# Halved first group, shifted past-state and weight steps, and a by-token state product in an AdaLN block

## The diff under test

The first group of past tiles is loaded by two transfers and goes through statistics, rstd, normalisation, transpose and modulation in two halves of two tiles. The correction of the key/value bias moves from POOL to DVE and ACT takes over small bias columns from DVE. The first six weight units run one slot later, and so do most of their transposes. The state addition of past tile t moves from slot t+1 to slot t+2. For own tiles the four state matmuls in the heads-on-partitions layout become two matmuls with tokens on partitions, accumulated after the transpose back; the unpadded state needs no zeroing. The gain columns move to later slots, and the second layernorm's negative mean and shift go to DVE and POOL. The warm-up matmuls read a tile of ones and number 20 where they were 16.

```diff
-SCALE_IN, DIVIDE_IN, ROUND_IN, FINISH_IN = ({k + lag: [k] for k in range(FC)} for lag in range(-1, 3))
+SCALE_IN, DIVIDE_IN, ROUND_IN, FINISH_IN = ({k + lag: [k] for k in range(FC)} for lag in range(0, 4))
...
-WEIGHT_JOBS_IN = {4: [("gu", 0, 0, 0)], 5: [("gu", 0, 1, 0), ("gu", 0, 0, 1)], 6: [("gu", 0, 1, 1)], 7: [("gu", 1, 0, 0)],
-                  8: [("gu", 1, 1, 0)], 9: [("gu", 1, 0, 1), ("gu", 1, 1, 1)], 11: [("wd", 0)], 13: [("wd", 1)], 14: [("wd", 2)]}
+WEIGHT_JOBS_IN = {5: [("gu", 0, 0, 0)], 6: [("gu", 0, 1, 0), ("gu", 0, 0, 1)], 7: [("gu", 0, 1, 1)], 8: [("gu", 1, 0, 0)],
+                  9: [("gu", 1, 1, 0)], 10: [("gu", 1, 0, 1), ("gu", 1, 1, 1)], 11: [("wd", 0)], 13: [("wd", 1)], 14: [("wd", 2)]}
...
-WARM_UP, KEEP_WARM = 16, {"mod": 2, "xT1": 3}
+WARM_UP, KEEP_WARM = 20, {"mod": 2, "xT": 3}
...
-        state = sb("state", [P, 2, SETS, RG, RW])
+        state = sb("state", [P, 2, DC, HPC, VE])
...
-            load_x(0)
+            for half in range(2):
+                two = slice(2 * half, 2 * half + 2)
+                sp.dma_start(x_past[:, two, :], x_tiles[0][:, two, :]).then_inc((in_first, in_x[0])[half], 16)
...
+                nc.gpsimd.memset(numT_sb[:, 0, :], 1.0).then_inc(W["warm_ready"], 1)
+                pool.wait_ge(W["warm_ready"], 1)
...
-                nc.gpsimd.memset(state[:].rearrange("p a j r e -> p (a j r e)"), 0.0).then_inc(S["padded"], 1)
...
-            def biases_low():
-                pool.wait_ge(W["kvbH_ready"], 1)
-                pool.wait_ge(W["consts"], 7)
-                nc.gpsimd.tensor_tensor(kvb_rest[:], brow[:], kvbH[:], ALU.subtract).then_inc(W["kvb_step"], 1)
-                pool.wait_ge(W["kvb_step"], 1)
-                nc.gpsimd.tensor_scalar(brow[:], kvbH[:], ident[0:2, 0:1], None, ALU.mult).then_inc(W["kvb_step"], 1)
-                nc.gpsimd.tensor_scalar(kvb_rest[:], kvb_rest[:], ident[0:2, 1:2], None, ALU.mult).then_inc(W["kvb_step"], 1)
-                pool.wait_ge(W["kvb_step"], 3)
-                nc.gpsimd.tensor_tensor(kvb_parts[:], kvb_rest[:], brow[:], ALU.add).then_inc(W["kvb_parts_ready"], 1)
+            def first_rstd(half):
+                two = slice(2 * half, 2 * half + 2)
+                pool.wait_ge(of_half("ve_ready", half), 1)
+                nc.gpsimd.tensor_tensor(rstd[:, 0, two], var_eps[:, 0, two], mhalf[:, 0:2], ALU.pow).then_inc(of_half("rstd_ready", half), 1)
...
-            front_rstd(0)
-            biases_low()
+            first_rstd(0)
+            first_rstd(1)
...
+            def biases():
+
+                nc.scalar.activation(bqk1[:], bqk, ACT.Copy, bias=1.0)
+                nc.scalar.activation(bqkn[:], bqk, ACT.Copy, scale=-1.0).then_inc(W["bqk_ready"], 1)
+                nc.scalar.activation(vext[:, :, :, :, DH:VE].rearrange("p a t h e -> p (a t) (h e)"),
+                                     flag.unsqueeze(1).broadcast_to([P, 2 * GT, HEADS]), ACT.Copy).then_inc(W["onecol_ready"], 1)
...
+            def first_modulate(half):
+                cols = slice(2 * half * P, 2 * half * P + 2 * P)
+                act.wait_ge(of_half("xT_ready", half), 1)
+                act.wait_ge(W["mod_ready"], 1)
+                nc.scalar.activation(hT[:, 0, 0, cols], work("front", 0, "xT0", half)[:, 0:2 * P], ACT.Identity,
+                                     scale=mod_f[:, 2:3], bias=mod_f[:, 0:1]).then_inc(of_half("hT_ready", half), 1)
...
-                if k == 0:
+                if t in (0, 2):
+                    pe.wait_ge(of_half("hT_ready", t // 2), DC)
+                elif k == 0:
...
+            def first_front(ch, half):
+                b = take(BANK[("front", 0, f"xT{ch}", half)], (of_half("hT_ready", half), DC))
+                if half == 0:
+                    pe.wait_ge(W["consts"], 7)
+                for k in range(2):
+                    pe.wait_ge(S["xn_ready"], 2 * half + k + 1)
+                    last = nc.tensor.transpose(b[:, k * P:(k + 1) * P], xn[:, 2 * half + k, ch * P:(ch + 1) * P], ident[:])
+                last.then_inc(of_half("xT_ready", half), 1)
...
-                pe.wait_ge(S["state_ready"], u + 1)
...
-                for j in range(SETS):
-                    nc.tensor.matmul(numT[:, j, :], state[:, u % 2, j].rearrange("p r e -> p (r e)"),
-                                     phiT[:, par, j * RG // HPC, k * P:(k + 1) * P],
...
-                                            start=False, stop=(at == HEADS - 1), skip_group_check=True)
+                                            start=True, stop=True)
...
-                    last = nc.tensor.transpose(b[:, j * P:(j + 1) * P], numT_sb[:, j, :], ident[:])
+                    nc.tensor.matmul(b[:, j * P:(j + 1) * P], numT_sb[:, j, :], ident[:], is_transpose=True,
+                                     start=(j == 0), stop=False, skip_group_check=True)
+                pe.wait_ge(S["state_ready"], u + 1)
+                for ch in range(DC):
+                    last = nc.tensor.matmul(numer[:, HPC * ch:HPC * (ch + 1), 0:VE], phi_of(t)[:, ch, :],
+                                            state[:, u % 2, ch].rearrange("p h e -> p (h e)"),
+                                            start=False, stop=(ch == DC - 1), skip_group_check=True)
                 last.then_inc(S["numer_ready"], 1)
...
+                if t >= PAST:
+
+                    pe.wait_ge(S["state_ready"], t - PAST + 1)
...
+                if s == 0:
+                    for ch in range(DC):
+                        first_front(ch, 1)
...
-                if 1 <= s < TILES:
+                if 2 <= s <= PAST:
+                    add_state(s - 2)
+                if PAST <= s < TILES:
                     add_state(s - 1)
...
+            def biases_low():
+                dve.wait_ge(W["kvbH_ready"], 1)
+                dve.wait_ge(W["consts"], 7)
+                nc.vector.tensor_tensor(kvb_rest[:], brow[:], kvbH[:], ALU.subtract).then_inc(W["kvb_step"], 1)
+                dve.wait_ge(W["kvb_step"], 1)
+                nc.vector.tensor_scalar(brow[:], kvbH[:], ident[0:2, 0:1], None, ALU.mult).then_inc(W["kvb_step"], 1)
+
+            def bias_parts():
+                dve.wait_ge(W["kvb_step"], 2)
+                nc.vector.scalar_tensor_tensor(out=kvb_parts[:], in0=kvb_rest[:], scalar=ident[0:2, 1:2], in1=brow[:],
+                                               op0=ALU.mult, op1=ALU.add).then_inc(W["kvb_parts_ready"], 1)
...
+            def first_norm(half):
+                dve.wait_ge(of_half("rstd_ready", half), 1)
+                for k in range(2 * half, 2 * half + 2):
                     nc.vector.tensor_scalar(xn[:, k, :], x_of(k), mv[:, 0, k, 0:1], rstd[:, 0, k:k + 1], ALU.subtract,
                                             ALU.mult).then_inc(S["xn_ready"], 1)
...
-                    of_chunk = state[:, u % 2].rearrange("p (c j) r e -> p c (j r) e", c=DC)
                     for ch in range(DC):
-                        last = nc.vector.tensor_tensor(of_chunk[:, ch, :, 0:VE], state_sum[:, ch],
+                        last = nc.vector.tensor_tensor(state[:, u % 2, ch], state_sum[:, ch],
                                                        headmask.unsqueeze(2).broadcast_to([P, HPC, VE]), ALU.mult)
                     last.then_inc(S["state_ready"], 1)
                 if is_own(s - 2):
...
-            biases()
-            stats(0)
-            first_norm()
+            first_stats(0)
+            first_stats(1)
+            biases_low()
+            first_norm(0)
+            bias_parts()
+            first_norm(1)
             modulation()
-            first_modulate()
+            first_modulate(0)
             stats(1)
+            first_modulate(1)
```

More of the change, by code:

```diff
@@ L105, in work_banks @@
     bank, turn = {}, 0
-    start = [("mod",), ("front", 0, "xT0"), ("front", 0, "xT1"), ("bias",)]
-    late = {3: [("gain",)], 4: [("rows", 0)], 5: [("rows", 1)]}
+    start = [("mod",), ("front", 0, "xT0", 0), ("front", 0, "xT1", 0), ("bias",), ("front", 0, "xT0", 1), ("front", 0, "xT1", 1)]
+    late = {4: [("rows", 0)], 5: [("rows", 1)], 6: [("gain",)]}
     order = {-1: start}
@@ L184, in adaln_block @@
         bnst1, mv1 = sb("bnst1", [P, 2, 6]), sb("mv1", [P, 2, 2])
-        var_eps1 = sb("var_eps1", [P, 2])
+        var_eps1, nmean1 = sb("var_eps1", [P, 2]), sb("nmean1", [P, 2])
         x_past = phiT[:].rearrange("p a c n -> p (a c n)")[:, 0:PAST * D].rearrange("p (t d) -> p t d", d=D)
@@ L203, in adaln_block @@
         ga_row = sb("ga_row", [P, D], stack=prep)
-        gains = sb("gains", [P, DC], stack=prep)
+        gains, gcol = sb("gains", [P, DC], stack=prep), sb("gcol", [P, 2, DC], stack=prep)
         qv, qa = (sb(n, [P, 2, 2 * D], stack=prep) for n in ("qv", "qa"))
@@ L241, in adaln_block @@
         in_mod = [sem(f"in_mod{j}") for j in range(2)]
-        names = """consts zeroed silu_ready bqk_ready onecol_ready mod_full mod_ready kvb_ready
```

(84 more changed lines are left out.)

14 lines of the change are left out of this document (1 added, 13 removed).

## The program it belongs to

```python
h = layernorm(x) * (1 + ca) + sa
q, k, v = phi(h @ Wq.T + bq), phi(h @ Wk.T + bk), h @ Wv.T + bv   # phi = elu + 1, 16 heads of 16
kv_prefix = cumsum(k outer v)      # causal linear attention over 2048 tokens
out = (q @ kv_prefix) / (q . cumsum(k) + 1e-6)
x = x + ga * (merge(out) @ Wo.T + bo)
h = layernorm(x) * (1 + cb) + sb
# every fp4_linear quantises both operands in blocks of 16 to the FP4 grid
x = x + gb * fp4_linear(silu(fp4_linear(h, w_gate)) * fp4_linear(h, w_up), w_down)
```

## The kernel as it stood

| what | value |
|---|---|
| time, median of 3 runs | 195.42 us |
| time of the profiled execution | 194.89 us |
| its span, slowest core (core 5) | 193.1 us |
| spans of the eight cores | 188.1 to 193.1 us |
| PE busy | 172.0 us (89%) |
| DVE busy | 140.1 us (73%) |
| POOL busy | 113.3 us (59%) |
| ACT busy | 101.3 us (52%) |
| PE busy from 90 to 120 us | 28.62 of 30 us |
| PE busy from 20 to 40 us | 18.02 of 20 us |

### Profiler output for the unedited kernel

One profiled execution on the slowest core, in us unless ns is written; L12 is line 12 of the kernel. 1 busy time (PEld: TensorE's weight loads), 2 busy tenths in 40 slices (PEclk: granted clock), 3 DMA queues, 4 the chain that ended last, 5 costly groups with the idle time before them and its releaser, 6 DMA issues.

```text
span 193.1 us, 3469 instructions; the slowest of 8 cores (188.1 to 193.1 us)
## 1 busy us (share of the span) xinstructions
PE 172.0 (89%) x1197; PEld 130.8 (68%) x1197; DVE 140.1 (73%) x349; ACT 101.3 (52%) x205; POOL 113.3 (59%) x160
## 2 busy tenths in 40 slices
PE   2989889999969998999989989698599999999784
PEld 2973555644757854578868868565488887888663
DVE  0479898873778672475877887797598899867871
ACT  2226979789868674362756365415134534333420
POOL 5397462698277846032474897568586876443540
PEclk9999999999996999999999999969969999999999
DMA  5999950000000000000000000000000000000010
GB/s 104 249 301 305 329 194 8 0 0 2 0 0 3 0 3 0 0 3 2 0 5 0 3 0 3 0 0 0 0 2 31 2 27 27 3 27 27 0 54 31
DMA packets 6677, 8.43 MB, mean 44 GB/s; under 512 B 514, under 2 KB 5506, under 8 KB 6660
## 3 DMA queue, kind: packets, MB, share of 16 engines
q1 hardware_dynamic: 6512, 8.19, 14.2%
q10 hardware_dynamic: 148, 0.01, 0.1%
HBM read 7.16 MB, written 1.05 MB: 42 GB/s over the span
## 4 chain that ended last, share of the span: by engine, by line
PE 48%; DVE 22%; ACT 10%; issue 9%; POOL 6%; DMA 3%; ACTq 0%; POOLq 0%; DVEq 0%
PE banks L985 14%; PE banks L1008 7%; PE banks L844 4%; PE banks L871 4%; PE banks L958 3%; DMA brow<-kv_bias 3%; PE banks L896 3%; PE banks L887 2%; ACT ex L617 2%; PE banks L919 2%; ACT ex L622 2%; DVE f_h L1295 2%; DVE f_hmax L1302 2%; POOL rstd L371 2%; ACT f_h L704 2%
## 5 line engine op out<-in xcount | busy, mean ns | idle before, releaser
L985 PE MATMUL banks<-guH,f_xqTH 128*128 128x512 f32 (+1 forms) x48 | 19.4, 404 | 3.2 <-DVE hqTL L1254 2.2
L427 POOL TENSOR_SCALAR_AFFINE_SELECT sT<-sT 128x1024 f32<-128x1024 f32 x8 | 8.8, 1095 | 18.1 <-ACT sT L657 18.0
L985 PE MATMUL banks<-guH,f_xqTL 128*128 128x512 f32 (+1 forms) x48 | 18.9, 393 | 0.0
L985 PE MATMUL banks<-guL,f_xqTH 128*128 128x512 f32 (+1 forms) x48 | 18.8, 391 | 0.0
L1008 PE MATMUL banks<-wdH,hqTH 128*128 128x256 f32 (+1 forms) x48 | 15.6, 324 | 1.8 <-DVE hqTL L1251 1.8
L813 PE MATMUL banks<-wqkv,hT 128*128 128x512 f32 x32 | 15.6, 609 | 1.2 <-ACT banks L599 0.9
L844 PE MATMUL banks<-hT,wqkv 128*128 128x512 f32 x32 | 15.1, 605 | 1.0 <-DVE phiT L1161 0.9
L460 POOL TENSOR_TENSOR f_ha<-f_ha,f_hnsc 128x704 f32<-128x704 f32 (+2 forms) x10 | 11.4, 1149 | 7.3 <-DVE f_ha L1288 7.0
L473 POOL TENSOR_TENSOR f_hv<-f_h,f_hr 128x704 f32<-128x704 f32 (+2 forms) x10 | 11.5, 1149 | 7.2 <-DVE f_hr L1308 7.2
L704 ACT ACTIVATE f_h<-banks 128x704 f32<-128x704 f32 x8 | 6.1, 758 | 17.3 <-PE banks L985 17.3
L1161 DVE SCALAR_TENSOR_TENSOR phiT<-banks,bqk,ex 128x512 f32<-128x512 f32 x8 | 6.0, 751 | 11.6 <-ACT ex L622 11.6
(11 more groups left out here) (172 smaller groups left out, 508.5 us busy)
## 6 DMA issues: line engine op xcount, KB each, us to landing
phiT<-x_first SPq DMA_DIRECT2D x2, 512.0 KB, 8.1
X<-x_own SPq DMA_DIRECT2D x2, 512.0 KB, 11.9
wmod_sb<-wmod SPq DMA_DIRECT2D x1, 1024.0 KB, 13.0
out<-X SPq DMA_DIRECT2D x8, 128.0 KB, 1.7
raw_d<-w_down SPq DMA_DIRECT2D x1, 704.0 KB, 11.4
raw_gu<-w_gate SPq DMA_DIRECT2D x1, 640.0 KB, 10.6
raw_gu<-w_up SPq DMA_DIRECT2D x1, 640.0 KB, 10.9
wmod_sb<-wmod SPq DMA_DIRECT2D x1, 512.0 KB, 7.8
```

Source lines behind the costliest of these rows:

```text
L427: nc.gpsimd.affine_select(out=b, in_=b, compare_op=ALU.is_ge, fill=0.0, base=0, pattern=[[0, HPC], [1, P]], channel_multiplier=-1).then_in ...
L985: last = nc.tensor.matmul(banks[:, 3 * p + piece, 0:w], x[:, p, kc, :], g[:, kc, lo:lo + w], start=(n == 0), stop=(n == len(products) - 1))
```

## Expected

The prediction took a single chain to bound the start and mostly PE to bound about 57 to 119 us. Gains of 1.3, 2.0 and 0.8 us, 4.1 off 195.42, gave 191.3 us, range 188.8 to 194.3 us.

## On the chip

Run time went up by 1.8%.

| | kernel before | changed kernel |
|---|---|---|
| median of 6 runs | 195.25 us (193.6 to 214.19) | 207.29 us (198.11 to 208.96) |
| runs, disturbed ones left out | 193.6 to 195.42 us | 198.11, 198.81 us |
| ratio of these runs | 1 | 1.018 (95%: 1.010 to 1.026) |

In four of the six runs of the changed kernel, and in five of six when it was repeated, two or more cores ran at a much lower granted clock than the rest (0.82 to 0.86 on average); the ratios leave such disturbed runs out for every kernel, the medians that stand beside a ratio further down would shift by at most 0.2 us without them, and of the profiled execution (207.03 us) only cores 0 to 5 are read.

A forecast was written before the change was run, and what follows sets the result against it.

The forecast's parts named there:

- The start: Chain from input landing to the first past projection: halves let rstd follow the bias earlier, 1.3 us net gain.
- The state part: Own slots: PE's state work falls from 0.89 us to 0.66 us or less, saving 0.25 to 0.4 us a slot.
- The sum of 2.0 us over seven slots: Own slots: the state part's saving, times about seven slots in which PE sets the pace, gives 2.0 us.
- the later state additions and weight units loosen waits by 0.8 us: Slots 0 to 8, where DVE, ACT and POOL alternate in the chain: looser cross-engine waits give 0.8 us.
- the sum of 4.1 us off 195.42 us: Whole kernel: the gains at the start, in the state part and from looser waits give 191.3 us.
- The counter-case: Slots 7 to 11: shifted weight units pile up DVE and POOL work, delays eat the gain and more; about 197 us.

## Review

### Why the prediction was wrong

**The main cause.** The change leaves PE idle for 1.8 to 2.1 us at five places before 90 us, where the kernel before has one such place, and behind 16 of the 30 such stretches in six cores the granted clock falls from 2.4 to 1.2 GHz for about 3.4 us. With 41 matmuls that nobody reads in those five stretches, and no wait taken out, the changed kernel took 191.78 us instead of 197.98, against 193.95 us for the kernel before on the same chip, and no core fell between 15 and 95 us. So without these falls the change is a gain of 1.5% (0.976 to 0.994 as a ratio), and with them it is a loss of about 2%. The size fits: the mean granted clock of all cores was 0.957 in the changed kernel's run and 0.984 to 0.992 with the fillers, about 0.031 of 190 us, or 5.9 us, and the mean span of the cores fell from 194.4 to 187.9-189.1 us. The kernel before was not filled, so what it would gain is open; it has only 4 falls in eight cores in that stretch.

The Trainium skill, page "TensorE: Matmul & The Clock Gate", section "HAM oscillation — how this bites in real kernels", tells of waits between bursts of matmuls after which the next burst runs at half clock. The trace here agrees in kind, with 0.50 granted after idle stretches of 1.9 to 2.1 us; the waits of that section, for DMA, are about 3 to 5 us, and here shorter ones were enough.

**What opened the five stretches** is read from which kernel has which wait of PE (us, from the waits and timelines of one core each; a dash is none worth the name). "Additions" are the state additions of past tiles, which the change moved one slot later; "back" means in the place of the kernel before:

| stretch, what PE waits for | before | late weights alone | changed | weights back | additions back | both back | state part back |
|---|---|---|---|---|---|---|---|
| slot 8, first scores | 1.9 | - | - | 0.7 | - | 0.6 | - |
| slot 1 to 2, projection | 0.9 | 0.9 | 1.9 | 3.1 | 1.2 | 2.3 | 1.9 |
| slot 5, weight unit from POOL | 0.4 | 0.5 | 2.1 | 1.5 | 0.5 | 0.4 | 2.1 |
| slot 9, mask from POOL | - | 1.1 | 2.1 | - | 2.1 | - | 1.0 |
| slot 10, query phi from DVE | 1.1 | 0.9 | 1.8 | 2.1 | 1.8 | 2.1 | 0.9 |
| slot 10, bank for weights | - | 1.9 | 1.9 | - | 1.9 | - | 1.9 |
| time, us | 194.84, 193.95 | 196.44 | 197.98 | 194.88 | 194.83 | 194.97 | 196.4, 197.5 |

No single part is the cause. The cheaper state part is 0.42 us shorter, and it also stands behind the waits of slots 9 and 10 where the old one stood ahead of them: with the old one put back, the wait for the mask is 1.0 instead of 2.1 us and the one for query phi 0.9 instead of 1.8. Late weight units add the waits of slot 9 and for the bank. The late state additions open those of slots 1 and 5: put back, they leave 1.2 and 0.5 us. Which falls occur differs from core to core, and the slowest core counts: the changed kernel has cores with four falls between 15 and 95 us, each of the kernels with one move or both put back has at most two. So undoing one part brings the time back, to 194.88 or 194.83 us, and undoing both, 194.97 us, does not bring twice as much. This reading of the parts is argued from the table; only that the falls make the loss is shown by a run.

**Step by step.** The start was forecast 1.3 us earlier and came 1.76 us earlier in the core read, 2.2 us on average: right, somewhat small. The state part was forecast to give 0.25 to 0.4 us a slot and gives 0.42 us; from one slot's scores to the next it is 5.39 us against 5.75 us late in the attention: right for such a slot. The sum of 2.0 us over seven slots did not come: with the weight units and the additions back and the clock held, a core without a fall takes 174.7 to 174.9 us from the first projection to the end, against 175.2 us in the kernel before. About 3 us are won behind the fourth scores, 1.6 us are lost up to the first scores and 1.1 us from the first to the fourth, where PE now waits longer for other engines. That the later state additions and weight units loosen waits by 0.8 us was wrong as a sum. With the clock held, the kernel with both moves took 191.78 us and the kernel without them 191.80 us, so no gain of theirs shows: they bring the first scores forward (53.5 us against 56.7 us in a core of each without a fall between 15 us and there), as forecast for slots 0 to 8, and lengthen the way from the first to the fourth scores from 23.6 to 27.5 us. Late weight units alone made the kernel before 1.6 us slower (196.44 against 194.84 us).

**The step that failed** is the sum of 4.1 us off 195.42 us, in two ways. It had no term for the clock: it took every microsecond of PE work or wait at full clock, and the falls cost 6.2 us (197.98 against 191.78 us). And with the clock held the gain was 2.2 us (191.78 against 193.95 us) and not 4.1, as the 0.8 us for looser waits did not show and most of the 2.0 us of the state part went into longer waits. That the filled kernel's 191.78 us lies so near to the forecast 191.3 us is luck: the kernel before ran at 193.95 us on that chip and not at 195.42. The trace before had the warning. Its one long wait, of 1.9 us before the first scores, was followed by a fall in four of eight cores, and the profiled core had lost 0.027 of its clock. The counter-case, 197 us by work piled up in slots 7 to 11, had nearly the time of the outcome but only a part of its cause: those waits exist, 5 us from the first to the fourth scores, but they stay in the kernel with the stretches filled, which is faster than the kernel before.

What stays open: why the wait in slot 1 is 3.1 us with the weights back and 1.9 us without, why a given core falls at one stretch and not at another, and what the falls after 95 us cost, of which the changed kernel with the fillers still has eight in eight cores.

### What to carry to other kernels

Before costing a change that takes work off a matmul engine that is nearly always busy, list its idle stretches and the granted clock behind each one: a cut that lengthens a wait of 1 us to 2 us can cost more than the work it removed, as a fall of about 3.4 us at half clock costs some 1.7 us (an estimate, 3.4 us times one half) and the state part saved 0.42 us. When a change moves work between slots, cost the stretch that it leaves as well as the one that it enters. A test that settles such a case cheaply is to fill the stretches with matmuls that nobody reads; if the time falls while the waits stay, it was the clock.

### What the hardware showed that was not expected

The granted clock fell to 0.50 after idle stretches of PE of only 1.8 to 2.1 us, in a kernel where PE is busy for about 88% of the span; in the cores read here every fall between 15 and 95 us comes within a few microseconds of an idle stretch of at least 1.8 us, and none of stretches of 1.3 us or less alone. Stretches of 1.5 us in slot 5, in all eight cores of the kernel with the weight units back, had none behind them. Yet late in the kernel, near 125 and 180 us, waits of 1.5 and 1.6 us, which every version here has, were followed by one in some cores; they were not filled. Six cores with the same instructions and the same waits had 1 to 4 falls between 15 and 95 us, at different places, and spans of 190.1 to 196.3 us. Matmuls of the identity with itself, of which nothing is kept, were enough to hold the clock at 1.00 from 15 to 95 us.
